# Patch scores, patch norms and source transposes of the next image, done in the routing stage

### What does this kernel compute?

```python
def reference(x, ...):                    # x: 4 images, 128 channels, 64 x 64
    # contextual attention, on x with group norm
    X = _gn(x); Xd = X[:, :, ::2, ::2]    # 32 x 32 positions
    conv_W = extract_patches(Xd, 3, 1, 1)             # 1024 patches, 3 x 3
    deconv_W = extract_patches(X, 4, 2, 1)            # 1024 source patches, 4 x 4
    norms = sqrt(sum(conv_W * conv_W, axis=(2, 3, 4)))
    scores = einsum('bpcuv,blcuv->blp', patches_of_Xd, conv_W / max(norms, 1e-4))
    yi = softmax(scores * mm * 10, axis=1) * mm       # mm: from the mask
    x = x + scatter_add(einsum('blij,blcuv->bcijuv', yi, deconv_W)) / 4
    # tokens: 4096 per image, width 128
    t = tokens(x)
    t = t + self_attention(_ln(t))                    # 4 heads
    # routing: each of 64 experts picks its 8 best of 4096 tokens
    n = _ln(t); probs = softmax(n @ gate_w.T + gate_b, axis=tokens)
    vals, idx = top_k(probs, 8)
    pooled = einsum('bked,bke->bed', n[idx], vals)
    t = t + scatter_add(expert_mlps(pooled), vals, idx)
```

### Which lines change?

The routing stage loads the next image at its start, into a buffer of its own, and loads it again into X later. Statistics and normalization of that image stand ahead of the token normalization on VectorE. TensorE then makes the scores of query tiles 0 and 1 (in parts by product and column shift), the sums of squares and the source transposes, interleaved with the turning back of tokens, the logits and the pooling; the logits go through two banks instead of eight. The parity copies of the source move from ScalarE to GpSimd. The stage for the first image does the same for that image. The contextual stage begins with the two score tiles in PSUM; in its loop ScalarE's exponentials of tile pt stand before the copies out of tile pt-1, where they stood after. Helpers that only moved (patch norms, their roots, the weights) are left out below.

```diff
+        def gram_part(pe, pt, product, v):
+            wt, part = ((0, first.low_hi), (0, first.low_lo), (1, first.low_hi))[product]
+            pe.wait_ge(sem("parts_ready"), 2 if product == 1 else 1)
+            pe.wait_ge(sem("shifted_ready"), 3 * wt + v + 1)
+            if pt:
+                pe.wait_ge(sem("squares_read"), 1)
+            begin = computed_from(pt)
+            for u in range(3):
+                for n in range(begin // 4, 2):
+                    lo = max(begin, 4 * n)
+                    win = part[:, u:u + LOW, v:v + LOW].rearrange("p (q t) c -> p t q c", t=LT)[:, lo:4 * n + 4]
+                    last = nc.tensor.matmul(ps[:, 2 * pt + n, (lo - 4 * n) * P:BANK],
+                                            first.shifted[wt][v][:, pt + u, :, :].rearrange("p q c -> p (q c)"),
+                                            win, start=(product == 0 and v == 0 and u == 0), stop=(product == 2 and v == 2 and u == 2))
+            if product == 2 and v == 2:
+                last.then_inc(sem("gram_done"), 1)
+        def sum_squares(pe):
+            pe.wait_ge(sem("squares_ready"), 1)
+            flat = first.sq[:].rearrange("p r c -> p (r c)")
+            for k, bank in enumerate((2, 3, 7)):
+                n = min(BANK, PAD * PAD - k * BANK)
+                last = nc.tensor.matmul(ps[:, bank, 0:n], ones[:], flat[:, k * BANK:k * BANK + n], start=True, stop=True)
+            last.then_inc(sem("squares_summed"), 1)
+        def read_squares(dve, chain):
+            dve.wait_ge(sem("squares_summed"), 1)
+            chain(nc.vector.tensor_copy(shuf[0][:, 0:2 * BANK], ps[:, 2:4, :].rearrange("p a n -> p (a n)")))
+            nc.vector.tensor_copy(shuf[0][:, 2 * BANK:PAD * PAD], ps[:, 7, 0:PAD * PAD - 2 * BANK]).then_inc(sem("squares_read"), 1)
...
+        def take_parities(pool):
+            pool.wait_ge(sem("parts_ready"), 1)
+            for a in range(2):
+                tiles = LT + a
+                for i in range(2):
...
+                        ins = nc.gpsimd.tensor_copy(into[:, :, q, :], first.xg[:, r0:r0 + 2 * tiles - 1:2, i:IMG:2])
+        def turn_source(pe, k):
+            pe.wait_ge(sem("parity_ready"), 4)
+            if k >= 3:
+                pe.wait_ge(sem("source_kept"), k - 2)
+            for n in range(4 * k, min(4 * k + 4, NX)):
+                a, i, t = source_tile(n)
+                last = nc.tensor.transpose(ps[:, 5 + k % 3, (n % 4) * P:(n % 4 + 1) * P], xs[:, a, i, t * P:(t + 1) * P], ident[:])
+            last.then_inc(sem("source_turned"), 1)
...
                 @block.tensor
                 def _(pe):
                     group_statistics(pe)
+                    for product in range(3):
+                        for v in range(3):
+                            gram_part(pe, 0, product, v)
+                    sum_squares(pe)
+                    for product in range(3):
+                        for v in range(3):
+                            gram_part(pe, 1, product, v)
+                    for k in range((NX + 3) // 4):
+                        turn_source(pe, k)
                 @block.scalar
                 def _(act):
                     group_root(act)
-                    shift_columns(act)
+                    shift_columns(act, 0)
+                    shift_columns(act, 1)
+                    root_norms(act)
+                    for k in range((NX + 3) // 4):
+                        keep_source(act, k)
...
+                prob, rest, other = xnT[0:E, :], rest_all[0:E, :], rest_all[:]
                     @block.sync
                     def _(sp):
+                        following = bass.ds((b + 1) & (NIMG - 1), 1)
+                        load_image(sp, other, following)
                         sp.dma_start(t_d[bass.ds(b, 1)].rearrange("a p n -> (a p) n"), X[:]).then_inc(sem("store"), 16)
                         sp.wait_ge(sem("store"), 16)
                         sp.wait_ge(sem("ln_tr"), NC)
-                        load_image(sp, bass.ds((b + 1) & (NIMG - 1), 1))
+                        sp.dma_start(X[:], x[following].rearrange("a c h w -> (a c) (h w)")).then_inc(sem("x_back"), 16)
                         sp.wait_ge(sem("scaled"), 4)
...
+                        def logits(g):
+                            pe.wait_ge(sem("ln_out"), g + 1)
+                            if g >= 2:
+                                pe.wait_ge(sem("logits_out"), g - 1)
+                            if g == 1:
+                                pe.wait_ge(sem("squares_read"), 1)
+                            nc.tensor.matmul(ps[0:E, 6 + g % 2, :], wgT[:], xnT[:, g * BANK:(g + 1) * BANK],
+                                             start=True, stop=True).then_inc(sem("logits_ready"), 1)
                         ln_tensor(pe)
-                        ln_tensor_back(pe, tok)
-                        for g in range(NC):
-                            pe.wait_ge(sem("ln_out"), NC if g >= 4 else g + 1)
-                            nc.tensor.matmul(ps[0:E, g, :], wgT[:], xnT[:, g * BANK:(g + 1) * BANK],
-                                             start=True, stop=True).then_inc(sem("logits_ready"), 1)
-                        pe.wait_ge(sem("logits_out"), NC)
+                        pe.wait_ge(sem("ln_raw"), NC)
                         group_statistics(pe)
+                        for v in range(3):
+                            gram_part(pe, 0, 0, v)
+                        for v in range(3):
+                            gram_part(pe, 0, 1, v)
+                        sum_squares(pe)
+                        for g in range(NC + 2):
+                            if g < NC:
+                                turn_back(g)
+                            if g >= 2:
+                                logits(g - 2)
+                            if g < 3:
+                                gram_part(pe, 0, 2, g)
+                            elif g < 9:
+                                gram_part(pe, 1, (g - 3) // 3, (g - 3) % 3)
+                        for v in range(3):
+                            gram_part(pe, 1, 2, v)
...
+                        pe.wait_ge(sem("kept_sel"), 4)
                         for j in range(NT):
-                            if j % 8 == 0:
-                                pe.wait_ge(sem("kept_sel"), j // 8 + 1)
                             last = nc.tensor.matmul(ps[:, 4, 0:E], tok[:, j, :], selT[:, j, :], start=(j == 0), stop=(j == NT - 1))
+                            if j % 4 == 3:
+                                turn_source(pe, j // 4)
                         last.then_inc(sem("pooled_done"), 1)
+                        turn_source(pe, LT)
...
-                        ln_scalar(act, tok, w[:], y[:], xnT)
                         for g in range(NC):
-                            act.wait_ge(sem("logits_ready"), g + 1)
-                            nc.scalar.activation(logit[:, g * BANK:(g + 1) * BANK], ps[0:E, g, :], ACT.Identity, bias=bg[:]).then_inc(sem("logits_out"), 1)
+                            act.wait_ge(sem("ln_tr"), g + 1)
+                            nc.scalar.activation(tok[:, 4 * g:4 * g + 4, :], ps[:, g % 4, :].rearrange("p (r n) -> p r n", n=P),
+                                                 ACT.Copy).then_inc(sem("ln_raw"), 1)
+                        act.wait_ge(sem("ln_var"), 1)
+                        nc.scalar.activation(y[:], w[:], ACT.Sqrt).then_inc(sem("ln_root"), 1)
+                        group_root(act)
+                        shift_columns(act, 0)
+                        shift_columns(act, 1)
+                        for g in range(NC + 2):
+                            if g < NC:
+                                act.wait_ge(sem("ln_back"), g + 1)
+                                nc.scalar.activation(xnT[:, g * BANK:(g + 1) * BANK], ps[:, 4 + g % 2, :], ACT.Copy).then_inc(sem("ln_out"), 1)
+                            if g >= 2:
+                                k = g - 2
+                                act.wait_ge(sem("logits_ready"), k + 1)
+                                nc.scalar.activation(logit[:, k * BANK:(k + 1) * BANK], ps[0:E, 6 + k % 2, :], ACT.Identity, bias=bg[:]).then_inc(sem("logits_out"), 1)
                         act.wait_ge(sem("top_ready"), 1)
                         nc.scalar.activation(topp[:], top[:], ACT.Exp, bias=nmax[:])
-                        nc.scalar.activation(prob[:], logit[:], ACT.Exp, bias=nmax[:], accum_out=zsum[:]).then_inc(sem("probs_ready"), 1)
+                        nc.scalar.activation(prob, logit[:], ACT.Exp, bias=nmax[:], accum_out=zsum[:]).then_inc(sem("probs_ready"), 1)
+                        root_norms(act)
...
                         chain = chain_of(dve, sem("chain_dve"))
-                        ln_vector(dve, chain, tok, st, mv, w, y, t)
+                        ln_statistics(dve, tok, st, range(NC // 2))
+                        channel_statistics(dve, chain, other)
+                        chain(ln_statistics(dve, tok, st, range(NC // 2, NC)))
```

(134 more changed lines are left out.)

137 lines of the change are left out of this document (52 added, 85 removed).

### Where does the old version spend its time?

How to read it: one execution, slowest core, us unless ns; L and a number is a source line. 1 busy time by engine, 2 the same in 40 slices (tenths; PEclk the granted TensorE clock), 3 DMA queues, 4 the chain that set the end, 5 groups by cost and what they waited for, 6 DMA issues and landing times. The chain is left out here.

```text
span 3417.6 us, 60506 instructions
## 1 busy us (share of the span) xinstructions
PE 3042.5 (89%) x25663; PEld 1385.9 (41%) x25663; DVE 2587.0 (76%) x2577; ACT 2451.8 (72%) x3030; POOL 232.3 (7%) x323
## 2 busy tenths in 40 slices
PE   4789999996978999998778999999587999999678
PEld 3644333333744333333554333333473433333345
DVE  4757888887556888888584888888675788888823
ACT  3319999995416999996533999998541899999520
POOL 1000000000000000000000000000000000000000
PEclk9899999997988999999789999999698999999879
DMA  0004555552001555554000465555100355555389
GB/s 29 1 0 87 121 125 126 118 126 79 1 0 38 128 116 120 126 118 124 14 0 1 112 131 115 124 124 114 63 1 0 75 115 122 125 119 126 87 301 353
DMA packets 66033, 325.12 MB, mean 95 GB/s; under 512 B 15489, under 2 KB 15905, under 8 KB 34513
## 3 DMA queue, kind: packets, MB, share of 16 engines
q0 software_dynamic: 36608, 251.67, 33.2%
q1 hardware_dynamic: 27984, 60.97, 5.3%
q10 hardware_dynamic: 1152, 8.39, 0.6%
HBM read 64.69 MB, written 21.43 MB: 25 GB/s over the span
## 5 line engine op out<-in xcount | busy, mean ns | idle before, releaser
L1282 DVE TENSOR_TENSOR S<-S,ring 128x2048 f32<-128x2048 f32 x736 | 1687.0, 2292 | 245.4 <-ACT ring L1262 197.2
L1262 ACT ACTIVATE ring<-ps 128x1536 f32<-128x1536 f32 x1024 | 1486.0, 1451 | 0.0
L1183 PE MATMUL ps<-ring,V 128*32 128x512 f32 x8192 | 1084.8, 606 | 0.0
L1256 ACT ACTIVATE ring<-ps 128x512 f32<-128x512 f32 x1024 | 614.1, 600 | 30.5 <-PE ps L1172 29.3
L1172 PEld LDWEIGHTS ps<-qhi,khi 32*128 32x128 f32 x4096 | 196.9, 182 | 895.6 <-ACT ring L1256 858.7
L1172 PE MATMUL ps<-qhi,khi 32*128 32x512 f32 x4096 | 520.8, 498 | 38.8 <-ACT ring L1256 30.8
L1172 PE MATMUL ps<-qlo,khi 32*128 32x512 f32 x4096 | 416.5, 393 | 0.0
L1172 PE MATMUL ps<-qhi,klo 32*128 32x512 f32 x4096 | 414.6, 393 | 0.0
L1183 PEld LDWEIGHTS ps<-ring,V 128*32 128x32 f32 x8192 | 165.8, 108 | 386.4 <-issue 363.0
L1157 POOL DMA_DIRECT2D M<-ring x192 | 161.3, 840 | 1462.1 <-ACT ring L1262 779.5
L849 PE MATMUL ps<-C,XT 128*128 128x512 f32 x512 | 220.8, 593 | 5.8 <-DVE C L765 5.8
(11 more groups left out here) (252 smaller groups left out, 2450.8 us busy)
## 6 DMA issues: line engine op xcount, KB each, us to landing
M<-ring POOLq DMA_DIRECT2D x224, 1024.0 KB, 7.3
W<-in_L_ffn_weight_dram POOLq DMA_DIRECT2D x16, 1024.0 KB, 9.5
W<-in_L_ffn_weight_dram SPq DMA_DIRECT2D x16, 1024.0 KB, 14.3
X<-in_x_dram SPq DMA_DIRECT2D x20, 512.0 KB, 5.0
t_scratch<-X SPq DMA_DIRECT2D x4, 2048.0 KB, 8.2
inverse_over_qlo<-zi_scratch SPq DMA_DIRECT2D x112, 64.0 KB, 4.2
tin<-t_scratch SPq DMA_DIRECT2D x3, 2048.0 KB, 12.7
out_dram<-tin ACTq DMA_DIRECT2D x6, 1024.0 KB, 5.9
```

The lines of the kernel that those rows point to most:

```text
L1183: last = nc.tensor.matmul(ps[h * D:(h + 1) * D, 7, :], V[:, kt, h * D:(h + 1) * D], PR[:, t % PBUFS, h * BANK:(h + 1) * BANK], start=(kt = ...
L1256: nc.scalar.activation(PR[:, t % PBUFS, 0:BANK], ps[:, 0, :], ACT.Exp, scale=SCALE1).then_inc(sem("exp_done"), 1)
L1262: nc.scalar.activation(PR[:, t % PBUFS, BANK:H * BANK], ps[:, s:s + 3, :].rearrange("p a n -> p (a n)"), ACT.Exp, scale=SCALE1).then_inc(s ...
L1282: nc.vector.tensor_tensor(dst, dst, PR[:, t % PBUFS, :], ALU.add).then_inc(sem("tile_added"), 1)
```

### How fast was the old version?

| | |
|---|---|
| time before, median of 3 runs | 3416.27 us (3414.92 to 3420.13) |
| profiled execution, own time | 3419.31 us |
| its span | 3417.6 us |
| PE (TensorE matmul) busy | 3042.5 us, 89% |
| DVE (VectorE) busy | 2587.0 us, 76% |
| ACT (ScalarE) busy | 2451.8 us, 72% |
| POOL (GpSimd) busy | 232.3 us, 7% |

### Did it help?

Slower: a run takes 3.7% more time than it did.

The changed kernel takes 3546.08 us (median; 3538.28 to 3553.05) against 3416.76 us: 1.0373 times as long, 95% interval 1.0358 to 1.0388. Its profiled execution took 3543.33 us, with a span of 3541.6 us: 124.0 us more than the span before.

The account below looks back on a forecast made before the run. Barriers separate the stages, so each counts by its own chain: contextual -58, routing +144, first image +27 us sum to +113; less perhaps a tenth for unseen overlaps, 3520 us, range 3455 to 3570.

Parts of the forecast that it names:

- The prologue of the contextual stage: Contextual stage: two ready score tiles leave an estimated 3 us before the first exponentials, so the loop begins about 30.6 us earlier.
- The loop gets longer through ScalarE's order: Contextual loop: copies out wait behind exponential and maximum; 3.3 us new VectorE idle per tile, about 16 us per image.
- tiles 2 and 3 would hide the wait: Contextual loop: tiles 2 and 3, bound by TensorE, hide the 3.3 us idle; it shows from tile 4 on.
- The routing stage grows: Routing stages: later logits and added transposes at the pooling give about +36 us each, +144 us in all four.
- the forecast's own terms, 33 and 4: Routing stage: last logits come about 33 us later, and the pooling takes up 4 us of transposes.
- 13 for VectorE's image work and 20 for TensorE's scores and squares: Routing stage: 13 us image work precedes the token normalization; estimated 20 us scores and squares precede the last logits.
- The selection between logits and pooling: Routing stage: the selection takes its 19 us to the pooling as before.
- The forecast's strongest way to the other side: Routing: scores fill TensorE's idle around selection, growth only 20 us, loop loses nothing: -15, or 3400 us; chance of faster 0.13.
- The fourth routing stage prepares an image that no stage uses: Fourth routing stage: grows like the others, about +36 us, though nobody uses the image it prepares.
- The preparation of the first image: The first image's own stage, before the loop over images: grows by about 27 us.
- a tenth taken off the sum of +113 us: Whole kernel: overlaps not seen may take a tenth of the summed +113 us, giving 3520 us.

### Why was the prediction right?

It said 3520 us, 104 more than before; the kernel took 3546, 129 more. The main cause of the loss: the change took 30 us per image out of the contextual stage, and put 36 us into each of four routing stages (145.1 us in all) and 31 us into the preparation of the first image. Another part of the same change, ScalarE's exponentials ahead of its copies out in the contextual loop, cost 16 us more per image. Point by point:

- **The prologue of the contextual stage, what it does before its loop can turn, is gone: forecast 30.6 us per image, right.** With ScalarE's old order put back into the changed kernel, contextual stage and self-attention together take 2831.2 us over four images, against 2949.4 in the kernel before: 118.2 us less, 29.6 per image.
- **The loop gets longer through ScalarE's order: forecast 16 us per image, right.** VectorE folds the first half of tile pt-1 before it scales tile pt, and the fold needs the copies out. In the kernel before ScalarE began these copies ahead of the maximum of tile pt and ended them beside it; in the changed one they wait for the exponential, which waits for that maximum. VectorE then idles 3.38 us ahead of the first shuffle of a tile, less only for the last tile, and 101.2 us in all instead of 19.3. With the order put back alone the changed kernel fell from 3546.1 to 3484.1 us, and with the new order alone the kernel before rose from 3415.4 to 3486.5 us. That tiles 2 and 3 would hide the wait and the later ones show it came true as well: from the maximum of tile 2 to that of tile 3 it takes 11.3 us with either order, and from tile 3 on 10.9 us or a little more a tile with the new order against 7.5 to 8.5 with the old. In the traces of the changed kernel the order is worth 65.8 us over four images, 16.5 each.
- **The routing stage grows: forecast 36 us in each of four, right in sum; its split was off, and that the sum held is in part luck.** Measured 145.1 us, 36.3 each (the forecast's own terms, 33 and 4, make 37). The last logits came 34.3 us later (forecast 33, of it 13 for VectorE's image work and 20 for TensorE's scores and squares). Without the score matmuls the maxima of the logits came only 16.0 us earlier, and the kernel took 3486.3 us, 60 less. The other 18.3 us are VectorE's: 13.8 because the token normalization starts later (24.9 us into the stage instead of 11.1), and the rest goes with the patch norms, which now stand ahead of the maxima. So VectorE's part was put 5 us too low and the scores' part 4 us too high. The selection between logits and pooling stayed (17.7 us against 19.1), and in the pooling with its transposes TensorE was busy 16.7 us against 13.9 (forecast: 4 more).
- **Only part of the scores hides in idle time.** In the routing stage their matmuls keep TensorE busy for 27.8 us up to the maxima, and they cost 16.0: without them TensorE would wait for VectorE during part of that time. They can't use the idle time ahead of that, since they need the normalized image: until it is there TensorE is busy 6.54 us of the first 24.17, and after that without a gap, 40.25 us up to the maxima. The forecast's strongest way to the other side, scores that fill the wait for the selection, holds for the first of the two score tiles, if it is put there: with the scores moved behind the logits that tile fitted into the wait, and the kernel took 3512.5 us, 34 less.
- **The fourth routing stage prepares an image that no stage uses, forecast, and read from the trace:** it grew by 39.7 us (64.7 to 104.4), with nothing given back. A kernel that skips it wasn't tried.
- **The preparation of the first image: forecast +27, measured +30.9.** That is more than one contextual stage saves by its prologue (29.6).
- **The step that failed, a small one: a tenth taken off the sum of +113 us for overlaps not seen.** No overlap of that size showed: the stages, separated by barriers, gave +124 in the profiled execution (contextual stages and self-attention -52.4, routing +145.1, preparation +30.9, experts +0.3). Where each term had been read from a stage of its own, the sum was the better forecast.

What no run isolated is the part of VectorE in the routing's growth, some 18 us per stage; it rests on the trace of the kernel without scores, where VectorE is busy 44.5 of the 48.4 us up to the maxima. Nor was a kernel run with both ScalarE's old order and the scores behind the logits. If the two gains (62 and 34 us) add up, it would take about 3450 us, and about 3420 without the preparation in the fourth routing stage (another 30 us, by the 94.5 us that this stage takes with the scores behind the logits, against 64.7 before). By this estimate, which no run tests, the change would come out about level with the 3417 us of the kernel before.

### What carries over to other kernels?

Moving work across a barrier pays only as far as the stage that takes it has idle time on the right engine after the work's inputs are ready and before the stage's own chain needs that engine: look for this gap in the timeline, not for the engine's idle share. Ahead of a chain that ends in a barrier, moved work costs what it adds to that chain (here 16.0 us for 27.8 us of score matmuls), and it also runs in the iteration that needs none of it (here 39.7 us). And in a software pipeline, a loop in which one tile's later steps run beside the next tile's first ones, the order of instructions on a lightly loaded engine can set the period: what must be ready for the next engine early (here the copies out) belongs ahead of what waits for that engine's latest result.

### What did the runs show of the hardware?

**VectorE slows beside GpSimd's copies.** In the changed kernel's routing stage GpSimd copies the parities (every second row and column of the image) from 835.28 to 843.32; in this time many of VectorE's instructions take longer, small ones up to about twice as long. The changed kernel:

```profile
835.28 8.04 POOL L587 COPY C<-xg 128x256 f32<-128x256 f32 x16 [19.43 <-DVE low_hi L502]
...
836.26 1.44 DVE L505 TENSOR_TENSOR low_lo<-xg,low_hi 128x1024 fp32r<-128x1024 f32 x1
...
839.15 0.34 DVE L180 TENSOR_TENSOR y<-y,t 128x32 f32<-128x32 f32 x1
...
839.52 3.11 DVE L339 TENSOR_SCALAR tok<-tok,mv,y 128x128 f32<-128x128 f32 x8
...
851.49 6.23 DVE L339 TENSOR_SCALAR tok<-tok,mv,y 128x128 f32<-128x128 f32 x24
```

The kernel before, without GpSimd's copies:

```profile
808.47 0.19 DVE L152 TENSOR_TENSOR y<-y,t 128x32 f32<-128x32 f32 x1
...
849.18 1.22 DVE L455 TENSOR_TENSOR low_lo<-xg,low_hi 128x1024 fp32r<-128x1024 f32 x1
```

The normalization of a token tile takes 3.11/8 = 0.39 us beside the copies and 6.23/24 = 0.26 us after them. The small multiplication took 0.19 us in the kernel before, 0.34 here, and the image's low part 1.22 us before, 1.44 here. ScalarE copies shifted columns beside the low part in both kernels, so it isn't the cause. Not every instruction slowed: the reciprocal of 32 columns took 0.35 us before and 0.34 here. In this stage it cost little, as VectorE waited 7.39 us for TensorE's sums of squares right after. The Trainium skill, "GPSIMD Engine Reference", section "1. Specifications", says that GpSimd shares its SBUF interfaces with VectorE and contends with VectorE instructions of two SBUF inputs or in a two-port mode; this trace agrees for the two that read two tensors, with 0.34 beside 0.19 us and 1.44 beside 1.22 us. In which mode the normalization ran, which reads one, no run shows.

**TensorE stayed at the lower clock in a pooling that kept it busy.** Ahead of the pooling the changed kernel's TensorE was busy 6.88 of 16.68 us. The pooling (64 columns a matmul, with transposes between) then kept it busy without a gap in the profile, 10.00 of 10.00 us, and the granted clock of that stretch was still 0.50, the 1.2 GHz level; only in the last stretch it rose:

```profile
894.00:904.00 10.00, 10.00 (x50) 10.00 (x51) 2.25 (x2) 1.79 (x3) 0.00 (x0) 0.50 0.39 80
905.00:910.00 5.00, 5.00 (x43) 5.00 (x43) 0.01 (x1) 1.79 (x3) 0.00 (x0) 0.88 0.00 0
```

```profile
896.42 1.81 PE L754 MATMUL ps<-selT,tok 128*128 128x64 f32 x8
...
907.51 1.00 PE L754 MATMUL ps<-selT,tok 128*128 128x64 f32 x8
```

Eight pooling matmuls took 1.81 us in the first of these stretches and 1.00 us in the second. In the kernel before the whole pooling ran at 0.50 (13.91 us busy of 15.94). In the kernel with the scores behind the logits, where score matmuls of tile 1 stand between those of the pooling, eight took 1.00 us from the third group on.
